# Weighing attention values in one piece, with row scores issued one part ahead and FFN jobs behind a step's first score

## The edit

A step's values are weighed in one matmul of 512 columns for each head (two halves of 256 before), behind its third score. Each part of the row scores is issued one part earlier, the next step's first part ahead of the step's last score; the order of the heads changes with it. FFN jobs move behind the first score of the following step, ring entries with them. The evacuation of `obank` comes ahead of the last exponential of the next group's first step. In the stretch before the first group, filler matmuls on TensorE go from 2 to 6 at n = 17 and to 4 at n = 19, and a one-column exponential runs on ScalarE before its first copies of that stretch.

```diff
--- before.py
+++ after.py
@@ -41,7 +41,9 @@
 MROWS = 3
 SROWS = KROWS + MROWS
 HALF_Q = 16
-ORDER = (1, 3, 0, 2)
+ORDER = (1, 0, 2, 3)
+
+JOB_AT = 1
 
 
 STEPS = 2 * BT
@@ -56,6 +58,8 @@
 
 KEEP = 2
 
+MORE = {17: 4, 19: 2}
+
 HB = 2 * FF // BLOCK
 RSTEPS = 9
 
@@ -64,7 +68,7 @@
 
 
 
-JOB_STEPS = (3, 7, 11)
+JOB_STEPS = (4, 8, 12)
 ENTRIES = STEPS * HG + len(JOB_STEPS)
 
 
@@ -80,7 +84,10 @@
 
 def entry(G, s, j):
 
-    return s * HG + j + sum(t < s for t in jobs(G))
+    at = s * HG + sum(t < s for t in jobs(G))
+    if s not in jobs(G):
+        return at + j
+    return at + (JOB_AT if j == HG else j + (j >= JOB_AT))
 
 
 def build(nc, x, wqkv, bqk_in, bv_in, wout, bout, wgate, wup, wdown, out):
@@ -181,6 +188,7 @@
         mrem = sb("mrem", [P, 2, 32], F32)
         mrow = sb("mrow", [P, 2, MROWS, 32], BF16)
         o_e = sb("o_e", [P, 2, 512], F32)
+        idle = sb("idle", [P, 1], F32)
         den = sb("den", [P, 2, HG * T // P], F32)
         rden = sb("rden", [P, 2, HG * T // P], F32)
 
@@ -994,9 +1002,9 @@
                 gate(c, 2)
                 gate(c, 3)
 
-            def exps(G, s):
-
-                for j in range(HG):
+            def exps(G, s, js):
+
+                for j in js:
                     e = entry(G, s, j)
                     act.wait_ge(score_psum, G * ENTRIES + (e + 1))
                     if j == 0:
@@ -1026,13 +1034,19 @@
 
             def group(G, par, first, last):
                 for s in range(STEPS):
-                    exps(G, s)
-                    if s == 0 and not first:
+                    if s in jobs(G):
+                        exps(G, s, range(JOB_AT))
+                        ffn_job(G, par, s)
+                        exps(G, s, range(JOB_AT, HG))
+                    elif s == 0 and not first:
+
+                        exps(G, s, range(HG - 1))
                         evacuate(G - 1)
+                        exps(G, s, (HG - 1,))
+                    else:
+                        exps(G, s, range(HG))
                     if last and s == BT + 1:
                         evacuate(G)
-                    if s in jobs(G):
-                        ffn_job(G, par, s)
                 if last:
 
                     act.wait_ge(pv_done, GROUPS * STEPS)
@@ -1040,6 +1054,9 @@
                         cols = slice(n * 256, (n + 1) * 256)
                         nc.scalar.activation(o_e[:, 1, cols], obank[:, cols], ACT.Copy).then_inc(tail_evac, 1)
 
+
+            act.wait_ge(init_ok, 1)
+            nc.scalar.activation(idle[:, :], zero32[:, 0:1], ACT.Exp)
             for n in range(2):
                 act.wait_ge(first_turned, n + 1)
                 nc.scalar.activation(hqT[:, n, :], bank[1 + n][:, 0:3 * P], ACT.Copy).then_inc(first_copied, 1)
@@ -1153,6 +1170,16 @@
                         pe.wait_ge(stacks_in, (G + 2) * (16 * STACK_DMAS))
                     k = s - (STEPS - LEAD)
                     row_scores(G + 1, 1 - par, k // BT, k % BT, parts)
+
+            def next_maxima(G, par, s, last, part):
+
+
+                if part < 4:
+                    maxima_step(G, par, s, last, (part,))
+                elif s < STEPS - 1:
+                    maxima_step(G, par, s + 1, last, (0,))
+                elif not last:
+                    maxima_step(G + 1, 1 - par, 0, G + 1 == GROUPS - 1, (0,))
 
             def ring_wait(G, e):
 
@@ -1296,20 +1323,16 @@
 
                     if last and s >= LATE:
                         late_step(G, par, s)
-                    for part in range(0 if last and s >= LATE else 2):
-                        for k in (2 * part, 2 * part + 1):
-                            maxima_step(G, par, s, last, (k,))
-                            scores(G, par, s, (k,))
-                        if s == 1:
-
-                            for piece in range(2 * part):
-                                weigh(G, par, s - 1, piece)
-                        elif s > 0:
-                            weigh(G, par, s - 1, part)
-                        elif not first:
-                            weigh(G - 1, 1 - par, STEPS - 1, part)
-                    if s in jobs(G):
-                        ffn_job(G, par, s, tiles)
+                    for k in range(0 if last and s >= LATE else HG):
+                        next_maxima(G, par, s, last, k + 1)
+                        scores(G, par, s, (k,))
+                        if s in jobs(G) and k == JOB_AT - 1:
+                            ffn_job(G, par, s, tiles)
+
+                        if k == 2 and s > 0:
+                            weigh(G, par, s - 1, 0, whole=True)
+                        elif k == 2 and not first:
+                            weigh(G - 1, 1 - par, STEPS - 1, 0, whole=True)
                 if last:
                     weigh(G, par, STEPS - 1, 0, whole=True)
                     project(CHUNKS - 2, (2, 3))
@@ -1332,11 +1355,12 @@
                     turn_h(bank[1 + t], t).then_inc(first_turned, 1)
                 elif n > CT:
 
-                    for i in range(KEEP):
+                    for i in range(KEEP + MORE.get(n, 0)):
                         nc.tensor.matmul(bank[0][:, :], qk_p[:, 0, 0, 0, 0:P], qk_p[:, 0, 1, 0, :], start=True, stop=True)
             turn_down()
             pe.wait_ge(ones_in, 64)
             pe.wait_ge(first_copied, 2)
+            maxima_step(0, 0, 0, False, (0,))
             group(0, 0, True, False, 2)
             for G in range(1, GROUPS):
                 group(G, G % 2, False, G == GROUPS - 1, G + 2)
```

## The program it belongs to

```python
xn = _layernorm(x, axis=-1)
x = x + attn(xn) + ffn(xn)

# attn
qkv = (x @ W_qkv.T + b_qkv).reshape(B, T, H, 3 * hs)
q, k, v = qkv[..., :hs], qkv[..., hs:2 * hs], qkv[..., 2 * hs:]
att = jnp.einsum('bthd,bshd->bhts', q, k) / math.sqrt(hs)
att_prob = jax.nn.softmax(att, axis=-1)
att_v = jnp.einsum('bhts,bshd->bthd', att_prob, v).reshape(B, T, C)
return att_v @ W_out.T + b_out

# ffn, I = 352
h = jax.nn.silu(fp4_linear(x, w_gate)) * fp4_linear(x, w_up)
return fp4_linear(h, w_down)
```

## Where the time went without the edit

| what | value |
|---|---|
| median of 3 runs | 764.47 us (763.97 to 765.03) |
| profiled execution | 763.43 us, span 761.6 us |
| busy: PE, DVE, ACT, POOL | 722.8 (95%), 717.2 (94%), 641.3 (84%), 352.2 (46%) us |
| chain that ended last, by engine | DVE 71%, PE 25%, issue 2%, ACT 1%, DMA 1% |
| chain, by line | DVE maxima L800 58%, PE weighing L1223 9%, PE row scores L1141 8% |
| exponentials L1004 | 547.5 us busy, 1013 of 598 ns |
| DVE maxima L800 waiting for PE L1141, 125 to 700 us | 11.8 us in 23 waits, the longest 1.6 us |
| PE row scores at 119.00 us | 1.20 us idle before them, released by DVE L800 |
| ScalarE table load at 130.37 us, before the first exponential | 1.28 us |
| PEclk, slices of 19 us from 95 to 171 us | 0.9, 0.6, 0.8, 0.9 |

### One profiled run, no edit

How to read it: one execution, slowest core, us unless ns; L and a number is a source line. 1 busy time by engine, 2 the same in 40 slices (tenths; PEclk the granted TensorE clock), 3 DMA queues, 4 the chain that set the end, 5 groups by cost and what they waited for, 6 DMA issues and landing times.

```text
span 761.6 us, 17121 instructions
## 1 busy us (share of the span) xinstructions
PE 722.8 (95%) x6751; PEld 237.2 (31%) x6753; DVE 717.2 (94%) x813; ACT 641.3 (84%) x1224; POOL 352.2 (46%) x467
## 2 busy tenths in 40 slices
PE   2799998999999999999999999999999999999997
PEld 1455522323222323222323222223232223232343
DVE  6999998899999999999999999999999999999953
ACT  2677712899999999999999999999999999999983
POOL 3142297346363636373727272728281818180100
PEclk9899996899999999999999999999999999999998
DMA  6124311002020202020202220202022202020331
GB/s 159 44 81 121 97 33 43 3 4 72 4 72 4 73 4 73 5 71 5 71 5 71 60 71 5 72 4 71 5 71 60 72 5 70 5 71 5 85 99 56
DMA packets 43952, 38.09 MB, mean 50 GB/s; under 512 B 20224, under 2 KB 36240, under 8 KB 43872
## 3 DMA queue, kind: packets, MB, share of 16 engines
q1 hardware_dynamic: 43872, 37.00, 17.7%
HBM read 20.14 MB, written 16.79 MB: 48 GB/s over the span
## 4 chain that ended last, share of the span: by engine, by line
DVE 71%; PE 25%; issue 2%; ACT 1%; DMA 1%; DVEq 0%
DVE mx L800 58%; PE obank L1223 9%; PE mxbank L1141 8%; PE bank L1192 3%; PE bank L1176 2%; DVE late L741 1%; DVE probs L722 1%; DVE h_all L749 1%; PE mxbank L1258 1%; DVE probs L263 1%; DVE stats L623 1%; DVE late L263 1%; DVE probs L727 1%; DVE amax_h L762 1%; DVE amax L254 1%
## 5 line engine op out<-in xcount | busy, mean ns | idle before, releaser
L800 DVE TENSOR_REDUCE mx<-mxbank 128x1 f32<-128x1024 f32 x512 | 584.4, 1210 | 14.1 <-PE mxbank L1141 11.8
L1004 ACT ACTIVATE probs<-bank 128x512 f32<-128x512 f32 x1013 | 547.5, 598 | 18.0 <-PE bank L1176 8.6
L1223 PE MATMUL obank<-probs,v_g 128*32 128x256 f32 (+1 forms) x4000 | 322.2, 397 | 0.0
L1141 PE MATMUL mxbank<-kst,qst 48*128 48x512 bf16 x1024 | 311.5, 385 | 8.1 <-DVE mx L800 8.1
L1176 PE MATMUL bank<-qst,kst 51*128 51x512 bf16 x1013 | 308.0, 384 | 0.8 <-ACT probs L1004 0.7
L1223 PEld LDWEIGHTS obank<-probs,v_g 128*32 128x32 f32 x4000 | 80.6, 108 | 203.3 <-issue 115.0
L568 POOL TENSOR_TENSOR mrow<-mxT,zero 128x32 bf16<-128x32 f32 x32 | 8.1, 252 | 280.6 <-DVE mxT L808 280.6
L1141 PEld LDWEIGHTS mxbank<-kst,qst 48*128 48x128 bf16 x1024 | 56.9, 94 | 209.7 <-DVE mx L800 160.9
L473 POOL TENSOR_SCALAR late<-late 128x704 f32<-128x704 f32 x96 | 72.7, 781 | 2.7
L1176 PEld LDWEIGHTS bank<-qst,kst 51*128 51x128 bf16 x1013 | 57.8, 94 | 18.4 <-ACT probs L1004 16.9
L286 POOL TENSOR_TENSOR qk_p<-late,qk_p 128x512 bf16<-128x512 f32 x16 | 21.3, 1355 | 53.7 <-DVE probs L270 53.6
(11 more groups left out here) (136 smaller groups left out, 518.6 us busy)
## 6 DMA issues: line engine op xcount, KB each, us to landing
stacks_dram<-qk_p SPq DMA_DIRECT2D x48, 128.0 KB
o_dram<-o_e SPq DMA_DIRECT2D x15, 256.0 KB, 2.6
o_dram<-o_e SPq DMA_DIRECT2D x15, 224.0 KB, 5.3
qst<-stacks_dram SPq DMA_DIRECT2D x32, 96.0 KB
kst<-stacks_dram SPq DMA_DIRECT2D x32, 96.0 KB
x_all<-in_x SPq DMA_DIRECT2D x4, 512.0 KB, 5.5
qst<-stacks_dram SPq DMA_DIRECT2D x32, 64.0 KB
kst<-stacks_dram SPq DMA_DIRECT2D x32, 64.0 KB
```

What stands on the lines that cost most here:

```text
L800: nc.vector.tensor_reduce(mx[:, half, col:col + 1], mxbank[n % 2][:, :], AX_X, ALU.max).then_inc(max_read, 1)
L1004: nc.scalar.activation(probs[:, slot(G, s), order(G, s)[j], :], ring(G, e)[:, :], ACT.Exp, scale=SCALE).then_inc(probs_ready, 1)
L1141: m = nc.tensor.matmul(mxbank[n % 2][:, s * 512:(s + 1) * 512], qst[64 * p:64 * p + KROWS, par, i, half, t * P:(t + 1) * P], kst[64 * p:64 ...
L1223: m = nc.tensor.matmul(obank[32 * k:32 * k + 32, cols], v_g[:, par, i:i + 2, :].rearrange("p a b -> p (a b)"), probs[:, slot(G, s), k, col ...
```

## Forecast, written ahead of the run

The prediction took VectorE's maxima to set the pace in attention; 764.5 less 5.5 us of VectorE idle time there and 4.5 us ahead of it gave 754.5 us, range 750.0 to 760.5.

## Timing with the edit

Run time went up by 8.5%.

The changed kernel takes 831.02 us (826.46 to 841.39, 4 runs) against 764.22 us before: a ratio of 1.0849 with a 95% interval of 1.0808 to 1.0889. It is 67 us slower, where 754.5 us was forecast.

What follows compares the result with a forecast made beforehand.

Steps and rivals of the forecast that it cites:

- A step costs TensorE 1.96 us, so VectorE at 2.26 us sets the pace: Long attention stretch: one-piece weighing cuts TensorE's step from about 2.21 to 1.96 us, 0.3 us under VectorE.
- ScalarE is not the limit: Long attention stretch: claimed that ScalarE does not bound the steps; no size given.
- The gain expected in this step: Long attention stretch: only VectorE's idle time can return, about 8 us over 580 us, of which 5.5 us taken.
- Row scores issued one part ahead keep VectorE fed over jobs: Attention: maxima parts issued one ahead should keep VectorE fed over jobs and evacuations; no separate size given.
- half clock in attention: Attention rival: TensorE's 0.3 us pauses bring half clock, steps near 3.9 us, ten cost 16 us, about 771; slower 0.07.
- The start: Stretch from 120 to 140 us: fillers cover most of a 1.20 us pause; 4.5 us gained if the clock holds.

## Afterwards

### Why the prediction was wrong

The main cause of the slowdown from 764 to 831 us is the one-piece weighing, through a loop over the ring of three score banks. Put alone into the kernel before, behind the fourth score of a step, it takes the time to 804.91 us, 41 us more. The second cause is the move of the FFN jobs behind the next step's first score, which lays open the load of the next group's stacks: alone it takes the time to 787.78 us, 24 us more.

Inside the change the two weigh about the same. With the jobs and the one row score that needs the new stacks placed as before, and everything else changed, the kernel took 796.33 us: 35 us came back and 32 us of loss stayed. So it is partly chance that 41 and 24 us make 65.5 of the 66.8 us: the whole change also gains something at the start, and it has more load waits (24.5 us against 18.7) and more falls of the clock behind them (eight against three) than the moved jobs alone. The new order of the heads and the earlier evacuation were not run alone.

**A step costs TensorE 1.96 us, so VectorE at 2.26 us sets the pace: this is the step that failed.** A plain step takes 2.40 us. The figure for the work was right: the whole weighing takes 1.00 us in the new loop too. What failed is that a step's length was taken for the larger of two engines' work. TensorE and ScalarE also hand banks to one another, and TensorE's queue is in order. Four scores a step on three banks: a score's bank is wanted again by the third score behind it. So in each step there is a way that goes score 0.39, hand-over 0.04, exponential 0.60, hand-over 0.04 (302.03 to 303.11 in the trace of the change), then the score that reuses the bank and the change to weighing, 0.32, then the weighing, and then the score that closes it. With the whole weighing of 1.00 us it is 1.08 + 0.32 + 1.00 = 2.40 us, above the 2.26 us of VectorE. With one half of 0.57 us in it, as before (408.25 in the trace before), the same sum gives 1.97 us, an estimate, and VectorE's 2.26 us hide it. No engine is full in such a loop: ScalarE pauses 0.33 us in each step, and VectorE starts a maximum every 1.19 to 1.20 us, not every 1.13.

There is a rival loop: the block of 1.00 us also stands between the row scores that VectorE waits for, and the chain of waits runs through VectorE's two maxima of 2.37 us as well. Cutting each exponential from 512 to 256 columns, with the weighing kept whole and half of each score tile left out, decides between them. VectorE then read 16 tiles at 2.29 us a step with no wait, though nothing of TensorE's work had changed. That ties the 2.40 us to the way through ScalarE; without it a step comes close to VectorE's 2.26 us.

All of it could be added up from the records of the kernel before: 0.39 of a score, 0.60 of an exponential, 1.00 of a whole weighing near the end of the kernel. That ScalarE is not the limit was said with no row beside it, and spare time of ScalarE does not bear on the loop. The gain expected in this step came from VectorE's idle time, 1.54 us in 100 us: over 580 us that makes 8.9 us and not about 8, but nothing of it was returned.

The Trainium skill, Perfetto Trace Analysis, under Optimization Strategy of Identifying Performance Opportunities, says that one gap repeated over a stretch on an engine that should be saturated can mean too few buffers for the next tile. The 0.33 us pause of ScalarE in every step is such a gap, but on an engine that did not set the pace, so the trace agrees in part only. The Trainium skill, PSUM — Partial Sum Buffer, Specifications (TRN2), gives 8 banks of 512 fp32 values in a partition; the kernel's tiles of three, twice two and one take all eight, so a fourth bank for the ring is not to be had without taking it from another tile. No run tried a longer ring.

**Row scores issued one part ahead keep VectorE fed over jobs: only half of the matter was looked at.** The position of a job was costed as work and not as time that covers something else. In the kernel before the job of 1.53 us at the end of step 3 stands ahead of the first row score that needs the next group's stacks, whose loads can begin only when the old group's last score is done. The last load lands 11.03 us after the first issue (394.31 to 405.34 in the changed kernel). The kernel before asked 11.4 us after it (401.12 to 412.50), and its waits for the load between 140 and 700 us sum to 0.4 us. The change moves the job behind that row score and the row score ahead of step 3's last score, and TensorE asks after 9.4 us: it waits, 24.5 us over 14 groups. With the job again ahead and that one row score behind it, all else as changed, the waits fell to 0.7 us and the kernel took 796.33 us. How much of the longer waits comes from the row score issued ahead was not run apart from the job.

**The clock.** I had named half clock in attention as the strongest way to the slow side, from the small pause in every step. At plain steps of 2.40 us, with their pauses, it did not fall: with the load waits repaired the granted clock is 1.00 through all of attention. In the profile of the change it fell behind eight of the 14 load waits, and a group then took 44.0 to 44.5 instead of 42.2 to 42.5 us. So the clock adds to the second cause, and the named way was wrong in what sets it off.

**The start.** For the stretch from 120 to 140 us 4.5 us were taken, if added fillers keep the clock up over a pause of 1.20 us. In the run with the load boundary repaired that pause is 0.34 us (at 118.45), the clock is 1.00 from 116 to 128 us and 0.95 over the stretch from 104 to 140 us, and VectorE is busy 33.44 us of it, against 30.25 before: 3.2 us gained.

```profile
104.00:140.00 36.00, 33.31 (x137) 8.15 (x139) 30.25 (x30) 9.07 (x18) 27.67 (x32) 0.76 0.08 24
...
104.00:140.00 36.00, 33.62 (x161) 9.08 (x166) 33.44 (x34) 11.25 (x26) 29.01 (x36) 0.95 0.09 24
```

The first line is the kernel before, the second that run. With short exponentials the clock was 1.00 all through and VectorE busy 35.47 us. In the profile of the change itself the clock fell already at about 105 us, and VectorE is busy only 27.15 us there. So the start gained 3 to 5 us in the runs whose clock was 0.95 or above in that stretch, near the 4.5 us taken, and lost 3 us in the profile of the change. The fillers and the early table load were not run alone, so how much of the gain is either's stays open.

**Row scores one part ahead** show no harm as they stand in the change, where the weighing lies between two tiles: with the load boundary repaired a group takes 40.97 us with them, and 41.16 us where the whole weighing alone was put into the kernel before. With the weighing put back in halves behind the second and fourth score they cost 2.60 us a step and the kernel took 847.31 us, since a half then stands between the two parts of one tile. Whether parts ahead gain anything by themselves was not tried.

### What to carry to other kernels

Before making a block of work on an in-order queue larger, write down the loop through each ring that crosses it: producer, hand-over, consumer, hand-over, then all that stands on the queue up to the same place one period later. Compare that sum with the period, not only the engines' work; slack of an engine is of no use if a loop is longer. When work is moved, ask also which transfer it has been covering, and keep the issue of the two halves of a double tile together.

### What the runs showed of the hardware

The granted clock of TensorE stayed at 2.4 GHz in steps with several short pauses (1.00 over attention at 40.97 us a group). Waits for a load were followed by 1.2 GHz in some groups and not in others. In the profile of the change the eight that were are of 1.65 to 2.11 us and the six that were not of 1.41 to 1.72 us. With the jobs alone moved the clock fell behind waits of 1.50, 1.53 and 1.97 us and not behind one of 2.06 us, and with short exponentials it stayed up behind one of 2.33 us. So the length of a wait alone does not tell whether the clock falls. It fits with this that the times of the changed kernel spread over 15 us and those of the repaired one over 2 us.

The busy share of TensorE fell only from 95% to 92% while its plain step went from 2.26 to 2.40 us and its work in a step shrank: a matmul's record is 0.39 us alone and costs 0.22 us in a row, so busy time says little of what it could still take on.
